# A routed expert layer: the first product turned round, with its weights held and the rows moved

### Which function is being tuned?

```python
# B=32, T=256, D=256; eight experts, two per row, hidden 512
scores = sigmoid(xf @ gate_w.T)
_, sel = top_k(scores + expert_bias, 2)
for e in range(8):
    w_t = sum(where(sel == e, top_scores, 0), axis=-1)
    h = square(relu((xf * w_t[:, None]) @ w_up[e].T))    # 256 -> 512
    acc += h @ w_down[e].T                               # 512 -> 256
x = x + tanh(g_ffn[1]) * acc
```

### What does the change do?

Up products take a 128x128 piece of the expert's first weights as the held operand and the 256 turned rows as the moving one: 24 matmuls of 256 columns a tile. h then stands hidden-unit by row, the form that the second product holds, so the 8 transposes of h a tile go. The held operand is read at a fixed address: ScalarE copies the expert's high parts (128x1024) and VectorE its low parts into `own_hi` and `own_lo`, two buffers each, two tiles ahead. `ht_hi` and `ht_lo` are made from h in SBUF instead of from PSUM. The order on TensorE becomes up(j+1), x_turn(j+2), down(j). The loop bounds are written for any number of tiles (72 as before), the GpSimd and SyncE loops do the same work, and the spare buffer goes.

```diff
@@ -235,20 +238,22 @@
         raw = [sbuf(loading, f"raw{i}", [P, 1024]) for i in range(RAWS)]
         loading.close()
         relu = [sb2(f"relu{b}", [P, HID]) for b in range(NB)]
-        h = [[sb2(f"h{i}{b}", [P, HID]) for b in range(NB)] for i in range(2)]
+        h = [sb2(f"h{b}", [P, HID]) for b in range(NB)]
         y = [sb2(f"y{i}", [P, NB, D]) for i in range(RING)]
-        spare = sb2("spare", [P, 1024])
+        xt_hi = [sb2(f"xt_hi{i}", [P, NK, ROWS], F32R) for i in range(2)]
+        xt_lo = [sb2(f"xt_lo{i}", [P, NK, ROWS], F32R) for i in range(2)]
         up_hi = sb2("up_hi", [P, E, NK * HID], F32R)
         up_lo = sb2("up_lo", [P, E, NK * HID], F32R)
         down_hi = sb2("down_hi", [P, E, NH * D], F32R)
         down_lo = sb2("down_lo", [P, E, NH * D], F32R)
-        ht_hi = [[sb2(f"ht_hi{i}{b}", [P, NH, P], F32R) for b in range(NB)] for i in range(2)]
-        ht_lo = [[sb2(f"ht_lo{i}{b}", [P, NH, P], F32R) for b in range(NB)] for i in range(2)]
+        ht_hi = [[sb2(f"ht_hi{i}{b}", [P, NH // NB, ROWS], F32R) for b in range(NB)] for i in range(2)]
+        ht_lo = [[sb2(f"ht_lo{i}{b}", [P, NH // NB, ROWS], F32R) for b in range(NB)] for i in range(2)]
+
+        own_hi = [sb2(f"own_hi{i}", [P, NK, HID], F32R) for i in range(2)]
+        own_lo = [sb2(f"own_lo{i}", [P, NK, HID], F32R) for i in range(2)]
         xe = [sb2(f"xe{i}", [P, NB, ROW]) for i in range(RING)]
         ids = [sb2(f"ids{i}", [P, NB], U32) for i in range(RING)]
-        xt_hi = [sb2(f"xt_hi{i}", [P, NK, ROWS], F32R) for i in range(2)]
-        xt_lo = [sb2(f"xt_lo{i}", [P, NK, ROWS], F32R) for i in range(2)]
-        bank_x, bank_y, bank_ht = bankA, bankB, (bankC[:], sc[:, 4])
+        bank_x, bank_y = bankA, bankB
...
-        def in_order(fori, up, x_turn, down, h_turn):
+
+        def in_order(fori, parts, up, x_turn, down):
 
             def step(k, j, end=None):
+                parts(k, j)
                 if end is None or j + 1 < end:
                     up(k, j + 1)
                 if end is None or j + 2 < end:
                     x_turn(k, j + 2)
-                h_turn(k, j)
-                if j > 0:
-                    down(k, j - 1)
+                down(k, j)
 
             x_turn(0, 0)
             up(0, 0)
             x_turn(0, 1)
             for j in range(RING):
                 step(0, j)
-            with fori(0, NT // RING - 2) as k:
+            with fori(0, LOOPS) as k:
                 for j in range(RING, 2 * RING):
                     step(k, j)
-            k = NT // RING - 2
-            for j in range(RING, 2 * RING):
-                step(k, j, 2 * RING)
-            down(k, 2 * RING - 1)
+            for j in range(RING, RING + LAST):
+                step(LOOPS, j, RING + LAST)
 
 
         block = keep.enter_context(nc.Block())
...
@@ -1172,6 +1184,12 @@
             part1_order({"part_hi": part_hi, "bias": bias, "keys_hi": keys_hi, "turned_start": turned_start, "turned": turned, "queries_hi": queries_hi,
                          "max_turned": max_turned, "exp": exp, "exp_rest": exp_rest, "gate_exp": gate_exp, "weigh": weigh}, act.Fori)
 
+            def own_part(k, j):
+
+                e = act.value_load(tile_table[0:1, bass.ds(k * RING + (j + NT), 1)], min_val=0, max_val=E - 1)
+                act.activation(own_hi[j % 2][:].rearrange("p k n -> p (k n)"), up_hi[:].rearrange("p e n -> p (e n)")[:, bass.ds(e * (NK * HID), NK * HID)],
+                               ACT.Copy).then_inc(sem("own_hi_ready"), 1)
+
             def xt_part(k, j):
 
                 act.wait_ge(sem("xe_used"), k * RING + (j + 1))
@@ -1183,21 +1201,30 @@
                     act.wait_ge(sem("up_done"), k * (NB * RING) + (NB * j + b + 1))
                     act.activation(relu[b][:], sc[:, NB * (j % 2) + b, :], ACT.Relu).then_inc(sem("relu_ready"), 1)
 
-            def ht_part(k, j):
-
-                for b in range(NB):
-                    act.wait_ge(sem("ht_done"), k * (NB * RING) + (NB * j + b + 1))
-                    act.activation(ht_hi[j % 2][b][:].rearrange("p k t -> p (k t)"), bank_ht[b], ACT.Copy).then_inc(sem("ht_hi_ready"), 1)
-
-            def down_part(k, j):
+            def y_part(k, j):
 
                 act.wait_ge(sem("down_done"), k * RING + (j + 1))
                 if j >= RING:
                     act.wait_ge(sem("added"), k * (RING * NB * 16) + (j - RING + 1) * (NB * 16))
                 act.activation(y[j % RING][:].rearrange("p b d -> p (b d)"), bank_y[:], ACT.Copy, scale=gates[:, 3:4]).then_inc(sem("y_ready"), 1)
 
-            in_order(act.Fori, up_part, xt_part, down_part, ht_part)
-
+            def parts(k, j):
+
+                for b in range(NB):
+                    act.wait_ge(sem("h_ready"), k * (NB * RING) + (NB * j + b + 1))
+                    act.activation(ht_hi[j % 2][b][:].rearrange("p k t -> p (k t)"), h[b][:], ACT.Copy).then_inc(sem("ht_hi_ready"), 1)
+                if j > 0:
+                    y_part(k, j - 1)
+                if k is not LOOPS or j + 2 < RING + LAST:
+                    own_part(k, j + 2)
+
+            act.wait_ge(sem("part_hi"), 2 * E)
+            act.wait_ge(sem("table_ready"), 1)
+            act.wait_ge(sem("id_next"), 2 * PAIRS)
+            own_part(0, 0)
+            own_part(0, 1)
+            in_order(act.Fori, parts, up_part, xt_part, lambda k, j: None)
+            y_part(LOOPS, RING + LAST - 1)
 
         @block.vector
         def _(dve):
...
@@ -1421,6 +1448,12 @@
                 "tile_rows": tile_rows, "part_lo": part_lo,
             }, loop)
 
+            def own_part(k, j):
+
+                e = dve.value_load(tile_table[0:1, bass.ds(k * RING + (j + NT), 1)], min_val=0, max_val=E - 1)
+                dve.tensor_copy(own_lo[j % 2][:].rearrange("p k n -> p (k n)"), up_lo[:].rearrange("p e n -> p (e n)")[:, bass.ds(e * (NK * HID), NK * HID)])\
+                   .then_inc(sem("own_lo_ready"), 1)
+
             def xt_part(k, j):
 
                 dve.wait_ge(sem("xt_hi_ready"), k * RING + (j + 1))
@@ -1430,22 +1463,30 @@
             def up_part(k, j):
 
                 for b in range(NB):
+                    if j > 0:
+                        dve.wait_ge(sem("ht_lo_ready"), k * (NB * RING) + (NB * (j - 1) + b + 1))
                     dve.wait_ge(sem("relu_ready"), k * (NB * RING) + (NB * j + b + 1))
-                    dve.scalar_tensor_tensor(out=h[j % 2][b][:], in0=sc[:, NB * (j % 2) + b, :], scalar=0.0, in1=relu[b][:], op0=ALU.max, op1=ALU.mult)\
+                    dve.scalar_tensor_tensor(out=h[b][:], in0=sc[:, NB * (j % 2) + b, :], scalar=0.0, in1=relu[b][:], op0=ALU.max, op1=ALU.mult)\
                        .then_inc(sem("h_ready"), 1)
 
-            def ht_part(k, j):
-
+            def parts(k, j):
+
+                for b in range(NB):
+                    dve.wait_ge(sem("ht_hi_ready"), k * (NB * RING) + (NB * j + b + 1))
+                    dve.tensor_tensor(ht_lo[j % 2][b][:].rearrange("p k t -> p (k t)"), h[b][:],
+                                      ht_hi[j % 2][b][:].rearrange("p k t -> p (k t)"), ALU.subtract).then_inc(sem("ht_lo_ready"), 1)
                 if j >= RING:
                     dve.wait_ge(sem("added"), k * (RING * NB * 16) + (j - RING + 1) * (NB * 16))
                 dve.tensor_copy(ids[j % RING][:], xe[j % RING][:, :, D]).then_inc(sem("ids_ready"), 1)
-                for b in range(NB):
-                    dve.wait_ge(sem("ht_hi_ready"), k * (NB * RING) + (NB * j + b + 1))
-                    dve.tensor_tensor(ht_lo[j % 2][b][:].rearrange("p k t -> p (k t)"), bank_ht[b],
-                                      ht_hi[j % 2][b][:].rearrange("p k t -> p (k t)"), ALU.subtract).then_inc(sem("ht_lo_ready"), 1)
-
-            in_order(dve.Fori, up_part, xt_part, lambda k, j: None, ht_part)
-
+                if k is not LOOPS or j + 2 < RING + LAST:
+                    own_part(k, j + 2)
+
+            dve.wait_ge(sem("part_lo"), 2 * E)
+            dve.wait_ge(sem("table_ready"), 1)
+            dve.wait_ge(sem("id_next"), 2 * PAIRS)
+            own_part(0, 0)
+            own_part(0, 1)
+            in_order(dve.Fori, parts, up_part, xt_part, lambda k, j: None)
         @block.tensor
         def _(pe):
             def product(dst, pairs):
...
@@ -1686,49 +1727,42 @@
 
             def x_turn(k, j):
 
-                if j > 2:
-                    experts["down", id(k), j - 3] = expert_of(k, j - 3)
+                if j > 1:
+                    experts[0] = expert_of(k, j - 2)
                 pe.wait_ge(sem(f"xe_in{j % RING}"), k * 16 + (j // RING + 1) * 16)
                 for n in range(NK):
                     for b in range(NB):
                         last = pe.transpose(bank_x[:, n * ROWS + b * P:n * ROWS + (b + 1) * P], xe[j % RING][:, b, n * P:(n + 1) * P], ident[:])
                 last.then_inc(sem("xe_used"), 1)
 
+
             def up(k, j):
 
```

(50 more changed lines are left out.)

### What did one profiled run look like?

The page is one execution under the profiler, slowest core; times in us unless marked ns, Lnnn a source line. Parts: engine busy times, 40 slices in busy tenths (PEclk is TensorE's granted clock), DMA queues, the critical chain, the costliest instruction groups (busy, mean ns, idle before and its releaser), DMA issues.

```text
span 1892.6 us, 41245 instructions
## 1 busy us (share of the span) xinstructions
PE 1709.3 (90%) x13746; PEld 1479.2 (78%) x13747; DVE 1049.6 (55%) x2777; ACT 688.7 (36%) x1257; POOL 732.2 (39%) x1002
## 2 busy tenths in 40 slices
PE   5799998999989899898998989987099999999996
PEld 3687777877878777787787877776089999999996
DVE  2465656656666665656656556565644444444442
ACT  1333323323233332333323323333344444444442
POOL 3133434334343334434444333432224444444444
PEclk9999999989999999999999989999599999999998
DMA  4310101101011010110101101031634445444443
GB/s 116 71 34 22 38 26 46 32 23 38 26 46 31 23 38 20 48 30 27 38 26 46 31 24 38 20 95 32 189 52 76 77 75 78 78 73 75 74 78 45
DMA packets 174251, 96.97 MB, mean 51 GB/s; under 512 B 103056, under 2 KB 167952, under 8 KB 174224
## 3 DMA queue, kind: packets, MB, share of 16 engines
q1 hardware_dynamic: 147344, 60.88, 13.4%
q0 software_dynamic: 26880, 35.73, 11.7%
HBM read 44.77 MB, written 46.76 MB: 48 GB/s over the span
## 4 chain that ended last, share of the span: by engine, by line
PE 60%; issue 17%; POOL 13%; DVE 4%; ACT 3%; DMA 1%; SPq 1%; POOLq 0%; ACTq 0%; DVEq 0%
PE bank L1454 23%; PE scores L1454 11%; POOL sorted_rows L1068 4%; PE bank L1644 4%; PE scores L1644 3%; PE bank L1510 3%; POOL rstd L1007 2%; PE scores L1601 2%; POOL x L1016 2%; PE scores L1588 2%; PE bank L1694 2%; PE bank L1716 2%; PE scores L1716 2%; ACT routed L1161 1%; PE scores L1626 1%
## 5 line engine op out<-in xcount | busy, mean ns | idle before, releaser
L1085 POOL DMA_INDIRECT out<-y,ids x144 | 224.2, 1557 | 319.1 <-ACT y L1197 230.7
L1434 DVE SCALAR_TENSOR_TENSOR h<-scores,relu 128x512 f32<-128x512 f32 x144 | 99.6, 692 | 264.6 <-ACT relu L1184 252.6
L1123 ACT ACTIVATE turned_x<-bank 128x512 f32<-128x512 f32 x160 | 95.5, 597 | 373.1 <-PE bank L1510 373.1
L1304 DVE TENSOR_REDUCE mx<-scores 128x16 f32<-128x1232 f32 x128 | 183.6, 1434 | 70.7 <-PE scores L1569 48.6
L1454 PE MATMUL bank<-w,turned_x 128*128 128x256 f32 x768 | 201.1, 407 | 10.6 <-ACT turned_x L1123 9.7
L1007 POOL TENSOR_TENSOR rstd<-var,half_power 128x2 f32<-128x2 f32 x96 | 67.8, 706 | 314.6 <-DVE var L1260 314.2
L1454 PEld LDWEIGHTS bank<-w,turned_x 128*128 128x128 f32 x768 | 146.1, 200 | 34.3 <-ACT turned_x L1123 11.8
L1068 POOL DMA_INDIRECT sorted_rows<-routed,place x128 | 129.3, 1010 | 111.0 <-ACT routed L1161 43.9
L1454 PE MATMUL bank<-down_hi,ht_hi 128*128 x576 | 168.5, 292 | 1.1 <-ACT y L1197 1.0
L1454 PE MATMUL bank<-down_lo,ht_hi 128*128 x576 | 162.6, 282 | 0.0
L1454 PE MATMUL bank<-down_hi,ht_lo 128*128 x576 | 162.5, 282 | 0.0
(11 more groups left out here) (203 smaller groups left out, 4003.2 us busy)
## 6 DMA issues: line engine op xcount, KB each, us to landing
xe<-sorted_rows SPq DMA_DIRECT2D x72, 257.0 KB, 3.1
x_new<-x_rows SPq DMA_DIRECT2D x32, 256.0 KB, 2.8
out<-x_end SPq DMA_DIRECT2D x32, 256.0 KB, 2.2
raw<-w_up_t SPq DMA_DIRECT2D x8, 512.0 KB, 6.3
raw<-w_down_t SPq DMA_DIRECT2D x8, 512.0 KB, 6.5
ctx<-ctx_t SPq DMA_DIRECT2D x32, 77.0 KB
vb<-v_rows SPq DMA_DIRECT2D x64, 38.5 KB
sorted_rows<-zero_rows SPq DMA_DIRECT2D x9, 257.0 KB
```

The costliest lines, as they stand in the source:

```text
L1085: pool.indirect_dma_start(out=acc, out_offset=bass.IndirectOffsetOnAxis(ap=ids[j][:, b:b + 1], axis=0), in_=y[j][:, b], in_offset=None, co ...
L1123: act.activation(turned_x[u][:].rearrange("p k t -> p (k t)"), bankA[:], ACT.Copy).then_inc(sem(f"t_ready{u}"), 1)
L1304: dve.tensor_reduce(mx[u][:, g, :, 0:2 * NC], sc[:, 0:NJ, 0:NC * PK].rearrange("p j (h s) -> p j h s", s=S), AX.X, ALU.max).then_inc(sem(f ...
L1434: dve.scalar_tensor_tensor(out=h[j % 2][b][:], in0=sc[:, NB * (j % 2) + b, :], scalar=0.0, in1=relu[b][:], op0=ALU.max, op1=ALU.mult)\
```

### How fast was the old version?

| what | value |
|---|---|
| time, median of 3 runs | 1899.62 us (1893.13 to 1899.84) |
| the profiled execution: time / span | 1894.43 us / 1892.6 us |
| PE busy over the span | 1709.3 us (90%) |
| 1500 to 1600 us: busy of PE, DVE, ACT, POOL | 100.00, 46.60, 47.70, 43.81 us |
| granted clock in that stretch | 1.00 |
| first and last scatter-add (L1085) start at | 1392.9, 1886.0 us |
| first y (L1197) starts at | 1391.34 us |

### What was predicted before the run?

The chain of scatter-adds was to bound the kernel: start at 1388 us plus 71 x 6.5 = 461.5 puts the last pair at 1849.5 instead of 1884.14, 35 us less, so 1865 us, 1850 to 1889 in 8 of 10 cases.

### Faster or slower?

New time over old: 0.9845, so faster.

| | before | after |
|---|---|---|
| median | 1897.52 us (1893.13 to 1899.84, 4 runs) | 1867.28 us (1862.45 to 1872.18, 4 runs) |
| ratio | | 0.9845, 95% interval 0.9826 to 0.9863 |
| span of the profiled execution | 1892.6 us | 1860.6 us |
| first / last pair of scatter-adds starts | 1392.92 / 1884.14 us | 1384.10 / 1852.27 us |
| mean from pair to pair (71 steps) | 6.92 us | 6.59 us (median 6.47) |

The time fell by 30 us, 1.55%. The forecast was 1865 us. The median before is that of this comparison, with one run more than the table ahead of the prediction.

A forecast was written before the change was run, and what follows sets the result against it.

The forecast's parts named there:

- TensorE's new tile: On TensorE: eight transposes go (-0.87 us), up products cost 2.87 instead of 2.75, so it needs 6.18 us a tile, not 6.93.
- The chain of scatter-adds takes over, at 6.5 us: Scatter-adds to DRAM: each pair waits for the previous landing, 6.37 us in the tail, put at 6.5; 71 steps make 461.5.
- y's four buffers fill and TensorE then waits: Ring of y between TensorE and the scatter-adds: it fills, and TensorE waits the rest of the 6.5 us tile beyond 6.18.
- The copies of the expert's weights were priced at nothing: Added copies on ScalarE (1.06 us) and VectorE (about as much): both under half busy, working two tiles ahead, so no cost.
- The way to the other side: VectorE's SBUF-to-SBUF work stretches scatter-adds from 1.56 to 1.95 us: chain 7.3 us, time 1922; slower by over 0.5%: 0.10.
- The earlier start: First tile's down no longer stands behind a third up: scatter-adds start some 5 us before 1392.9, at 1388.

### Why was the prediction right?

The main cause: the eight transposes of h a tile are gone from TensorE, which shortens its tile from 6.93 to 6.18 us, but less than half of these 0.75 us arrives, because the scatter-adds to DRAM form a chain that takes 6.59 us a tile. With two such chains instead of one (odd tiles added to a second tensor), the kernel after took 1838.5 us instead of 1867.3, at 6.18 us a tile; the same edit gave the kernel before only 4 us (1893.2 against 1897.4), at 6.92 us a tile. The forecast of 1865 us stands on this mechanism. That it came within 3 us of the median is in part luck: the chain ran 6.7 us longer than forecast and began 3.9 us earlier, and the two misses offset each other.

**TensorE's new tile.** The prediction took 0.87 us away for eight transposes, added 0.12 for making h in 24 matmuls of 256 columns instead of 12 of 512, and got 6.18 us. Measured with two chains of scatter-adds, where TensorE no longer waits for them: 2.88 us for the 24 up matmuls, 2.87 for down, 6.18 in all.

**The chain of scatter-adds takes over, at 6.5 us.** Its being the new limit was right: 69 of 72 pairs started at a landing, where before 53 waited for y. The size was 0.09 us a tile too small: 468.2 us from the first to the last pair, where 461.5 were forecast. The typical step was as forecast, 6.47 us in the median. 3.8 us of the 6.7 are ten scatter-add instructions stretched from 1.56 to as much as 2.12 us. What is left lies in a handful of steps of 7 to 9 us, among them one of 9.19 us in which POOL waited 3.08 us for nothing that the profile shows; the kernel before has such steps too (8.78 us), and what they are stays open. That y's four buffers fill and TensorE then waits was right too, but it came late: TensorE gained only some 0.5 us a tile on the scatter-adds, so it kept its 6.2 us for 33 tiles and was held back from the 34th on.

**The copies of the expert's weights were priced at nothing.** They do lie beside the path (1.06 us on ScalarE and 0.70 on VectorE a tile), since they still fit when TensorE ran at 6.18 us. But "nothing" missed their sign. With the copies left out, the kernel took 1883.6 us, 16 us more than with them. VectorE's copy stands between the landing that VectorE waits for, before it writes the row numbers `ids`, and its subtraction `ht_lo`, which makes the low part of h from h in SBUF. With the copy, the subtraction starts 3.26 us after `ids` (1602.70 to 1605.96 us). Without the copy it starts 1.90 us after `ids` (1601.69 to 1603.59), and runs while the second scatter-add opens at 1604.33; that one took 1.97 us instead of 1.56, and 39 of 144 took over 1.65 us, 35 of them from the 31st pair on, when VectorE already waited for a landing in every tile. Reading the subtraction's operand from PSUM, still without copies, put the time back to 1865.7 us, with no long instruction; the first to the last pair took 17.3 us less, of which the 39 long instructions account for 15.9. So the stretching is shown to be the cost of that variant; that the copy's length is what keeps the two apart is read from the timelines and was not tried by itself.

**The way to the other side** was that VectorE's new work in SBUF would hold up GpSimd and stretch all scatter-adds by 0.4 us, to 1922 us. The stretching is real, and where it struck it took 0.15 to 0.56 us, 0.38 in the mean, near the 0.4 assumed; but it struck 10 of 144. With the transposes taken out of the kernel before, and the parts of h made from SBUF, it struck 54, and the time was 1892.6 us against 1897.4, so little of the gain arrived.

The Trainium skill, "SBUF — State Buffer", section "Who interferes with whom", says that VectorE shares one pair of SBUF ports with GpSimd, that a VectorE instruction with two SBUF inputs contends with a GpSimd instruction that reads SBUF, and that one in a 2-port mode contends too, where whichever issues first gets the pair for the whole instruction. The traces agree as far as VectorE comes first: a subtraction with both inputs in SBUF that ran past the opening by 0.55 us stretched the scatter-add by 0.42 (in the kernel after, the scatter-add that opened at 1412.72 us and took 1.98). With one input in PSUM it stretched none of 46 in the version without copies, but two of 13 in the kernel after with this operand changed. They do not agree where GpSimd comes first: 44 copies in the kernel after began 0.05 to 0.18 us after the opening, and took 0.69 to 0.70 us beside a scatter-add of 1.56 to 1.58, so neither waited for the other to end. Which port is held, and when, no run here shows.

**The earlier start.** The forecast was 5 us, as down of the first tile no longer stands behind a third up. From the first transpose to the first scatter-add it was 24.10 us before and 18.23 after, 5.87 less. The first scatter-add itself came 8.8 us earlier; the other 2.95 us is the part ahead of it, which the change doesn't touch and whose end lay up to 7 us apart between variants of the same code, so it isn't counted for the change. The change itself is then worth 5.87 + 23.05 (491.22 - 468.17) = 29 us, where the medians differ by 30.

### What carries over to other kernels?

When an engine at 100% gets shorter work, look for the next chain in its shadow and price it from its own trace: here a serial chain of DMA landings with 0.5 us of slack took over half of the 0.75 us gain. A chain that waits for a landing each time can be relieved by a second destination with a semaphore of its own, if the two sums can be added later: here that took 29 us off, without the cost of that addition, which no run measured. And an all-SBUF VectorE subtraction next to DMAs that GpSimd issues can cost time even where VectorE has time to spare: compare the longest duration of the GpSimd instruction with its median, and see what VectorE runs when it opens.

### What did the runs show of the hardware?

A scatter-add instruction on GpSimd takes 1.56 us as a rule, but if VectorE is inside a 128x512 subtraction with both inputs in SBUF when it opens, it mostly takes 1.7 to 2.1 us: with such a subtraction in its first 0.3 us, 39 of 43 were stretched without the copies, 54 of 57 without the transposes in the kernel before, and 9 of 11 in the kernel after. The same subtraction with one input in PSUM takes as long (0.68 us) and stretched none of 46 without the copies and none of 11 in the kernel before, but 2 of 13 in the kernel after with that operand changed. A VectorE copy from SBUF to SBUF did it too where it was already running: the one that ran from 0.27 us before to 0.43 us after the opening made it 1.86 us. Leaving out the copies of the weights, 1.06 us a tile on ScalarE and 0.70 on VectorE, made the kernel 16 us slower; that this is because two engines then fall into step is read from the timelines.
